# Non-local attention stage: shift row at partition 96, its first instance made by four products and a copy, exponent scores 13 steps behind the maximum scores

### Which function is being tuned?

```python
def _L1_conv_ref(x, Wg, bg, Wz, bz):
    B, C, H, W = (4, 32, 32, 32)
    CI = C // 2
    b, c, h, w = x.shape
    n = h * w
    xf = x.reshape(b, c, n)
    g_x = jnp.einsum('bcn,oc->bno', xf, Wg) + bg
    theta = xf.transpose(0, 2, 1)
    f = jnp.einsum('bnc,bcm->bnm', theta, xf)
    f_div_C = jax.nn.softmax(f, axis=-1)
    y = jnp.einsum('bnm,bmo->bno', f_div_C, g_x)
    y = y.transpose(0, 2, 1).reshape(b, CI, h, w)
    W_y = jnp.einsum('oi,bihw->bohw', Wz, y) + bz[None, :, None, None]
    return W_y + x
```

### What does the change do?

The shift row moves from partition 127 to partition 96, so the maximum scores contract over 96 rows in place of 127. For unit 0 alone the row is formed in another way: four products with the maxima broadcast over 32 columns put all 512 values of the row on PSUM partitions 96 to 127 of bank 7, and ScalarE copies one of these rows straight to partition 96 of `rop`, with no transfer. The other seven units keep transpose, copy and transfer. The exponent scores run 13 steps behind in place of 16, rows start at step 9 in place of 10, values at 11 in place of 12.

```diff
--- before.py
+++ after.py
@@ -1011,16 +1011,18 @@
 
         BLOCKS = TOK // P
         PARTS = HALVES * IMGS
-        LEAD = 16
+        LEAD = 13
+        SHIFT_ROW = 3 * C
         SCORES = BLOCKS * PARTS
         QUEUED = BLOCKS // 2
-        ROWS_AT, VALUES_AT = 10, 12
+        ROWS_AT, VALUES_AT = 9, 11
         SUMS_LAG, COPY_AT, FINISH_AT = 3, 11, 14
         STEPS = SCORES + LEAD + FINISH_AT + 4
         py = ps[:, 6, :]
         pnum, pden = ps[:, 7, 0:P], ps[:, 7, P:2 * P]
         pg = ps[:, 7, 2 * P:4 * P].rearrange("p (m c) -> p m c", m=BLOCKS)
         pm = ps[0:QUEUED, 7, 2 * P:3 * P]
+        first_row = ps[SHIFT_ROW:SHIFT_ROW + C, 7, :]
 
 
         AHEAD = QUEUED
@@ -1056,7 +1058,7 @@
                     for signal in n_first:
                         pe.wait_ge(signal, 1 + m // BLOCKS)
                 after(pe, n_red, m - 2)
-                scores(ps[:, m % 3, :], lop[0:P - 1], rop[0:P - 1], i, *block_and_half(m)).then_inc(n_mx, 1)
+                scores(ps[:, m % 3, :], lop[0:SHIFT_ROW], rop[0:SHIFT_ROW], i, *block_and_half(m)).then_inc(n_mx, 1)
 
             def max_scores_ahead(m):
                 max_scores(m)
@@ -1067,6 +1069,12 @@
                 after(pe, n_cr, u)
                 after(pe, n_gv, (u + 1) // 2)
                 after(pe, n_nd, u - 2)
+                if u == 0:
+                    for s in range(QUEUED):
+                        mm = nc.tensor.matmul(first_row[:, s * P:(s + 1) * P], m8[:, 0, s:s + 1].broadcast_to([P, C]), ident,
+                                              start=True, stop=True)
+                    mm.then_inc(n_mt, 1)
+                    return
                 nc.tensor.transpose(pm, m8[:, u % 2, :], ident).then_inc(n_mt, 1)
 
             def values(i):
@@ -1078,7 +1086,9 @@
 
             def exp_scores(e):
                 u, nb = divmod(e, BLOCKS)
-                if nb == 0:
+                if nb == 0 and u == 0:
+                    pe.wait_ge(n_cr, 1)
+                elif nb == 0:
                     pe.wait_ge(n_c[u], 16)
                 after(pe, n_exp, e - 2)
                 scores(ps[:, 3 + e % 3, :], lop, rop, u // 2, nb, u % 2).then_inc(n_s, 1)
@@ -1192,6 +1202,9 @@
         def nl_scalar(act):
             def shift_rows(u):
                 act.wait_ge(n_mt, u + 1)
+                if u == 0:
+                    nc.scalar.activation(rop[SHIFT_ROW:SHIFT_ROW + 1, 0, 0:HALF], first_row[0:1], ACT.Copy).then_inc(n_cr, 1)
+                    return
                 nc.scalar.activation(cr[:, u % 2, :], pm, ACT.Copy).then_inc(n_cr, 1)
 
             def copy_values(i):
@@ -1258,7 +1271,7 @@
             def shift_row(u):
                 sp.wait_ge(n_cr, u + 1)
                 h = u % 2
-                sp.dma_start(rop[P - 1:P, u // 2, h * HALF:(h + 1) * HALF].bitcast(F32), cr[:, u % 2, :].bitcast(F32))\
+                sp.dma_start(rop[SHIFT_ROW:SHIFT_ROW + 1, u // 2, h * HALF:(h + 1) * HALF].bitcast(F32), cr[:, u % 2, :].bitcast(F32))\
                     .then_inc(n_c[u], 16)
 
             def beside(u):
@@ -1281,7 +1294,6 @@
                 beside(2 * i)
             sp.wait_ge(n_lo, 2)
             operands(1)
-            shift_row(0)
             operands(2)
             shift_row(1)
             operands(3)
```

### What did one profiled run look like?

How to read it: one execution, slowest core, us unless ns; L and a number is a source line. 1 busy time by engine, 2 the same in 40 slices (tenths; PEclk the granted TensorE clock), 3 DMA queues, 4 the chain that set the end, 5 groups by cost and what they waited for, 6 DMA issues and landing times.

```text
span 273.5 us, 8239 instructions; the slowest of 8 cores (270.2 to 273.5 us)
## 1 busy us (share of the span) xinstructions
PE 227.4 (83%) x3314; PEld 141.2 (52%) x3314; DVE 177.8 (65%) x298; ACT 176.2 (64%) x420; POOL 113.9 (42%) x140
## 2 busy tenths in 40 slices
PE   1876799999998846769999999884589999999981
PEld 1454656676664413326776676551158565555430
DVE  2045669999996225756897987604199968788222
ACT  1366537888776667827787777565550777777870
POOL 3211827999988123344797969210000001111111
PEclk9985569999999985659999999998599999999998
DMA  6824000000004200000000330000216610000000
GB/s 155 254 63 99 0 0 4 4 4 2 2 4 102 56 2 0 2 0 2 4 2 0 81 79 4 2 2 2 65 29 156 156 40 11 23 19 22 20 10 19
DMA packets 7477, 10.28 MB, mean 38 GB/s; under 512 B 1904, under 2 KB 4112, under 8 KB 7440
## 3 DMA queue, kind: packets, MB, share of 16 engines
q1 hardware_dynamic: 6992, 8.98, 13.6%
q10 hardware_dynamic: 448, 0.79, 1.1%
HBM read 2.80 MB, written 0.52 MB: 12 GB/s over the span
## 4 chain that ended last, share of the span: by engine, by line
PE 71%; DVE 12%; ACT 9%; issue 5%; DMA 2%; DVEq 0%; ACTq 0%
PE ps L1039 12%; PE ps L1093 6%; PE ps L518 6%; PE ps L523 6%; PE ps L508 5%; PE ps L529 5%; DVE mneg L728 5%; PE ps L541 4%; PE ps L337 3%; DVE qx L712 3%; PE ps L322 3%; PE ps L547 2%; PE ps L404 2%; PE ps L388 2%; PE ps L313 2%
## 5 line engine op out<-in xcount | busy, mean ns | idle before, releaser
L806 POOL TENSOR_TENSOR kbx<-k,cst 64x1024 fp32r<-64x1024 f32 x30 | 63.0, 2101 | 32.8 <-ACT k L628 16.8
L728 DVE TENSOR_REDUCE mneg<-ps 128x8 f32<-128x512 f32 x64 | 42.6, 688 | 17.7 <-PE ps L508 16.6
L642 ACT ACTIVATE ex<-ps 128x512 f32<-128x512 f32 x64 | 34.8, 602 | 21.7 <-PE ps L529 20.3
L1145 DVE TENSOR_REDUCE m<-ps 128x1 f32<-128x512 f32 x64 | 39.9, 676 | 10.6 <-PE ps L1039 10.4
L1039 PE MATMUL ps<-rop,lop 127*128 127x512 f32 (+1 forms) x128 | 41.4, 438 | 1.6 <-ACT ex L1220 0.9
L712 DVE TENSOR_TENSOR qx<-q,cst 128x1024 f32<-128x1024 f32 x16 | 38.6, 2411 | 0.1
L1220 ACT ACTIVATE ex<-ps 128x512 f32<-128x512 f32 x64 | 34.7, 603 | 5.6 <-PE ps L1039 5.5
L1234 POOL TENSOR_TENSOR tmp<-nd,rcp 128x128 f32<-128x128 f32 x7 | 3.2, 460 | 76.0 <-DVE rcp L1161 76.0
L508 PE MATMUL ps<-kbx,qm 128*128 128x512 f32 x64 | 26.5, 462 | 4.4 <-DVE mneg L728 4.4
L1039 PEld LDWEIGHTS ps<-rop,lop 127*128 127x128 f32 (+1 forms) x128 | 22.3, 192 | 14.7 <-DVE m L1145 4.8
L523 PE MATMUL ps<-bst,keyhot 128*128 128x512 f32 x64 | 27.8, 435 | 0.0
(11 more groups left out here) (123 smaller groups left out, 353.9 us busy)
## 6 DMA issues: line engine op xcount, KB each, us to landing
kbx<-byr SPq DMA_DIRECT2D x4, 256.0 KB, 5.1
kbx<-bmq SPq DMA_DIRECT2D x4, 256.0 KB, 3.8
kbx<-bmq SPq DMA_DIRECT2D x8, 128.0 KB, 3.2
lop<-hi SPq DMA_DIRECT2D x6, 128.0 KB, 2.3
rop<-hi SPq DMA_DIRECT2D x6, 128.0 KB, 2.4
cst<-shape_constants SPq DMA_DIRECT2D x1, 752.0 KB, 10.4
xa<-x_dram ACTq DMA_DIRECT2D x2, 256.0 KB, 5.7
byk<-biases_dram SPq DMA_DIRECT2D x4, 128.0 KB, 9.5
```

The source lines that it names most:

```text
L642: nc.scalar.activation(ex[:, b, i, :], ps[:, EXP_BANKS[i], :], ACT.Exp).then_inc(a_exp, 1)
L728: nc.vector.tensor_reduce(mneg[:, b, NH * t:NH * t + NH], ps[:, 2 + at % 2, :].rearrange("p (h m) -> p h m", h=NH), AX_X, ALU.max, negate= ...
L806: nc.gpsimd.tensor_tensor(pairs(kbx, b, a)[r], k32[r, b].unsqueeze(2).broadcast_to([64, 2, NH, WTOK]), head8[r].unsqueeze(1).unsqueeze(3). ...
L1145: nc.vector.tensor_reduce(m16[:, i % 2, nb, half:half + 1], ps[:, m % 3, :], AX_X, ALU.max).then_inc(n_red, 1)
```

### How fast was the old version?

| | before |
|---|---|
| time, median of 3 runs | 275.31 us (274.9 to 275.43) |
| the profiled execution's own time | 275.27 us |
| its span on the slowest core (of 8) | 273.5 us (270.2 to 273.5) |
| busy over the span: PE, PEld, DVE, ACT, POOL | 83%, 52%, 65%, 64%, 42% |
| share of the chain that ended last, PE, DVE, ACT, issue | 71%, 12%, 9%, 5% |
| the same, line 1039 (both kinds of scores), line 1093 (sums) | 12%, 6% |

### Faster or slower?

The kernel now needs 0.95% more time.

| | before | after |
|---|---|---|
| time, median of all runs | 275.03 us (5 runs) | 278.3 us (5 runs) |
| ratio of the undisturbed runs | | 1.0095, 95% interval 1.0067 to 1.0123 |
| the profiled execution's own time | 275.27 us | 278.3 us |
| its span on the slowest core | 273.5 us | 276.5 us |

The median of the kernel after includes one run in which one die was disturbed; the ratio leaves it out and stands for 2.6 us. The kernel became slower, as forecast, by about 1%; 275.03 x 1.0095 is 277.6 us, where 277.0 was predicted.

The account below looks back on a forecast made before the run. TensorE was taken to bound the stage from step 16 to the last maximum score. Terms -0.4 + 1.5 + 0.8 = +1.9 us, a little taken off for waits absorbing each other, gave 277.0 us; range 274.8 to 278.6 us.

Parts of the forecast that it names:

- The wait for values: Finish of unit 2i - 2 waits for the copy of image i's values: about 0.5 us, three times, +1.5 us.
- The shift row's late transfer: Units 1 to 7 have 4 steps from transpose to use in place of 6: 3.2 us needed, +0.8 us.
- the second unit: Unit 1, at ScalarE's pace, likely waits 0.3 to 0.8 us for its shift row.
- The products: Four broadcast products in the head, about 0.22 us each, give some 0.7 us back.
- The gain of the distance: Three steps less of LEAD, with the four broadcast products counted, net -0.3 to -0.5 us over the stage.
- Three steps fewer in the tail: The tail, at ScalarE's pace of 0.73 us a step, shrinks by 2.2 us.
- Head, middle and tail together: Head loses three steps, 1.4 us; middle grows by 2.6 us; tail shrinks by 2.2 us.
- the other partition and the 96 rows: Shift row on another partition and 96 rows in place of 127 in the maximum scores: counted as nothing.

### Why was the prediction right, and which of its terms were not?

The forecast was slower, 277.0 us; the time came out at 1.0095 of before (interval 1.0067 to 1.0123), about 277.6 us.

**The main cause.** With the exponent scores 13 steps behind, the sums, the values of an image and the finish of an earlier unit fall into the same step, and finish has to wait until ScalarE has copied the values out. TensorE, which has no idle time in the middle of the stage (14.28 us busy of 14.28), then stands still for 0.52 us each time, three times in all, and a full image period takes 15.27 in place of 14.28 us. Moving only the values of the old kernel into the step of sums and finish, with all else as before, made the kernel 1.0108 times as long (1.0073 to 1.0143) and its non-local stage 2.8 us longer, with the same 0.52 us wait three times. Moving finish one step on in the new kernel took the wait away and shortened that stage by 1.5 us, from 66.46 to 64.94 us, although it puts finish in a worse place. So the shared step is the largest part of the loss. Its price as a whole is shown only in the old kernel, 2.8 us; 1.56 us of it are the waits.

**The wait for values was forecast, but its price in a period was sized at half.** The prediction took the copy of 0.38 us and its hand-overs, 0.5 us three times, 1.5 us. The idle time is just that, 0.52 us. What it missed is that order on TensorE has a price of its own: the same eight products of values took 0.80 us behind scores and 1.00 us behind the sums, and finish took 0.44 us behind the sums and 0.64 us behind the wait. The three together are 0.92 us; a period with the exponent scores 16 steps behind, all else as in the new kernel, took 14.34 us, 0.93 us less than 15.27. The remaining 0.1 us against the old kernel's 14.23 to 14.28 us comes with rows and values one step earlier (14.36 us when only they were moved). The sums and finish load weights of 32 columns, scores and values of 128. The Trainium skill, TensorEngine Tiling (Array Packing), section Tiling Modes, says that changing the tiling mode drains TensorE. The rows agree in sign with that, and finish between scores took 0.57 to 0.61 us as well; that the drain is what costs the difference is argued, not shown.

**The shift row's late transfer was the wrong term.** The prediction charged 0.8 us for transfers that would miss their unit, on the count that 3.2 us from transpose to landing meets 3.2 us of work. The count was close: the last unit's row took 2.95 us from transpose to landing, 1.70 us of it the transfer, and it did hold the chain. But with that transfer and its wait left out the stage took 66.42 us against 66.46. VectorE's maxima, with two reciprocals of another unit between them, were late too, and held back the transpose and what stands behind it on TensorE; ScalarE's last exponent of the unit before started 57.4 and 57.5 us into the stage, and the exponent behind the next sums at 60.1 us in both kernels. In the second unit, where a wait was forecast as well, the chain shows no transfer. For the units between, the full periods leave no idle time but the 0.52 us.

**What the prediction lacked in its place.** Rows and values also moved one step earlier. In the head with the change VectorE's reductions follow each other without a gap, 3.09 us for five, and rows one step earlier make TensorE wait for the last one of a unit. Rows and values a step earlier alone, in the old kernel, cost 0.36 us of the stage, with a ratio of 1.0008 (0.9983 to 1.0034), too small for the whole time to show.

**The products cost what was said.** Forecast: some 0.7 us. Four products and the row at partition 96, alone in the old kernel, lengthened the stage by 0.77 us, ratio 1.005 (1.0031 to 1.0069), and 0.85 us when rows stand one step earlier. The two were not tried apart, but the loss lies ahead of the first values, where the products stand (0.99 us in the chain, where a transpose stood with 0.11).

**The gain of the distance was right in the tail and sized too small as a whole.** Three steps fewer in the tail were to bring 2.2 us: with the wait out of the way the last stretch took 17.04 us at 13 steps and 19.26 at 16. Head, middle and tail together were to bring 1.0 us. Going from 16 to 13 steps in the new kernel, with the shared step that comes with it, cost 1.11 us (from 65.35 to 66.46 us). With the shared step at the 2.8 us that it cost in the old kernel, the distance by itself brought about 1.7 us; this is an estimate, as that price is carried over from a kernel with 16 steps. With finish one step on, 13 steps gained only 0.4 us over 16 (64.94 against 65.35 us), because order has its price there too: the two full periods, which hold the same work at either distance, took 14.95 us against 14.34 and 14.37.

**The sum.** Rows and values a step earlier +0.36, partition and products +0.85, the distance about -1.7 and the shared step +2.8 (these two estimated as above, +1.11 together as measured): 2.3 us, the measured growth of the stage; the time's 2.6 us have the rest inside their interval. The prediction had -1.0 for the distance, +1.5 for the wait and +0.8 for late rows, 1.3 us in all, and 0.7 us for the products. So it was near for partly the wrong reasons, and that is luck: the shared step and the gain of the distance were both sized too small, the late rows cost nearly nothing, and the earlier rows were left out.

**What the stage does not account for.** The prediction counted nothing for the other partition and the 96 rows. The whole time hints at a cost outside the stage, and it is open. With 16 steps in the new kernel the ratio stands for 2.4 us (1.5 to 3.3) where the stage grew by 1.2 us, and with finish one step on for 1.7 us (1.1 to 2.3) where it grew by 0.8 us. Part of it lies behind the last reciprocal, where core 2 took 0.2 to 0.3 us more than before in both. In all five kernels with the row at partition 96 some cores were granted a lower clock than any core of a kernel with the row at 127, as told at the end. Partition, 96 rows and products were not tried apart.

The Trainium skill, Perfetto Trace Analysis, section Matmuls, advises independent groups of matmuls to go through different PSUM banks, so that one is copied out while the next is formed. Values and finish share a bank here and finish waits for the copy by a semaphore; with values in a bank of their own the wait might not be needed, but that was not tried.

### What carries over to other kernels?

In a software pipeline a shorter distance changes which operations share a step: before changing it, list for each wait how many steps lie between producer and consumer, modulo the period, and look for one that becomes zero. On an engine without idle time, a rearrangement can win only that engine's idle time at the ends, and any new hand-over in the loop is paid at full price and every period. Count with it the order of the operations around it: here that cost nearly as much as the wait (0.40 us beside 0.52 us). A transfer on the chain that ended last need not be worth its length: here 1.70 us on it were worth 0.04 us, because another path was as late.

### What did the hardware show?

The same small products have different prices by their neighbours: values 0.80 us behind scores, 1.00 us behind sums; finish 0.44 us behind sums, 0.57 to 0.61 us between scores.

The cores enter the stage up to 4 us apart. On core 4 of the kernel after, TensorE's clock was low ahead of the stage; the windows of core 4 and of core 2 over roughly the same work (second contraction, first maxima, filling products; core 2's begins about 1 us earlier in it) read, core 4 first:

```profile
196.85:205.39 8.54, 8.41 (x57) 5.88 (x58) 6.09 (x14) 4.43 (x6) 0.00 (x0) 0.53 0.17 38
```

```profile
192.30:199.30 7.00, 6.67 (x72) 3.69 (x56) 4.55 (x11) 3.66 (x5) 0.00 (x0) 0.82 0.14 33
```

The granted clock is 0.53 in the one, that is nearly all the time at 1.2 GHz, and 0.82 in the other. TensorE was busy for 8.41 of 8.54 us and for 6.67 of 7.00 us. The twenty filling products took 3.98 us in core 4's chain and 2.40 us on core 2, where they are not in the chain:

```profile
196.70 2.40 PE L337 MATMUL ps<-cst 128*128 128x128 f32 x20
```

On core 4 they end at 205.39 us, after core 4's first maximum has begun (204.49 us), and so delay the second; from there to the last reciprocal core 4 took 67.05 us, 0.6 us more than core 2. It is the core that sets the time of this execution.

This is no single case. Of the executions that the ratios use, 19 of 256 cores had a mean granted clock below 0.895 (0.889 at the lowest) in the five kernels with the row at partition 96, and such a core was the slowest in 11 of 32 executions, three of the five of the kernel after among them. In the kernel before and the two made from it with the row at partition 127 it was none of 392 cores, the lowest clock being 0.900. So the new row goes with a low clock on some cores; the window above already contains its 96-row products. How it does so no experiment here shows.
